# Gated delta-rule attention, across stage: a ScalarE copy of the quarters' sums, read by the fold in two halves in later slots

## The chip, the core and the metric

The kernel runs on one core of a Trainium2 chip. Five engines work side by side and meet at semaphores: TensorE (PE: matmuls, and PEld for its weight loads), VectorE (DVE), ScalarE (ACT), GpSimd (POOL) and SyncE (SP), which issues most DMAs. The metric is device time in microseconds; before the change the median of three runs is 7591.2 us.

## What is computed

A layer on x of 16 sequences x 512 tokens x 128 features, in float32: layer norm of (x + attention(x)), then layer norm of (x + mixture-of-experts(x)). The change is in the attention, a recurrence over the tokens with a state of 64x64 for each sequence, each of 8 heads and each of 8 modes m:

```
def step(S, inp):
    q_t, k_t, v_t, b_g, b_beta = inp
    S = S * jnp.exp(b_g)[..., None, None]
    kv = jnp.einsum('mbhk,mbhkv->mbhv', k_t, S)
    dv = (v_t[None] - kv) * b_beta[..., None]
    S = S + k_t[..., :, None] * dv[..., None, :]
    o_t = jnp.einsum('mbhk,mbhkv->mbhv', q_t, S)
    return (S, o_t)
...
o = jnp.einsum('tmbhv,hm->bthv', ys, mode_w)
```

The output o is a sum over the modes with weights mode_w; it is then gated and projected.

## The kernel before

The program is a row of stages with a barrier behind each: token scalars, `within_chunks` (for every chunk of 32 tokens the matrices that don't depend on the state), `across_chunks` (the recurrence from chunk to chunk), the gate and projection, norms, routing, experts. The change touches `across_chunks` alone, L1093 to L1445. Sequence lengths are cut into NCH = 16 chunks of C = 32 tokens, so with B = 16 sequences there are TURNS = 256 turns, one after the other, each for one chunk of one sequence and all heads and modes. There is one `state` in SBUF: 128 partitions (2 x 64 keys), then LO = 4 modes, 8 heads, 64 values. HI = 2 and LO = 4 make the 8 modes; a mode lo is 2l + e, and e (E = 2 values, the lane) lies in the free dimension of `rest`.

A turn works through four quarters q of HQ = 2 heads. For a quarter:

- `read_state(n, q)` (L1255, PE, 16 matmuls): products of the state with the chunk's keys and queries into PSUM `p_h`, one set of two banks for all quarters. It waits for the load of `kq_in[q]`, for `added` (the state is up to date) and for `rest_ready` of the quarter before (`p_h` is free).
- `make_rest` (DVE): L1411 scales `p_h` in place, L1416 adds the values and writes `rest[q]`, a buffer of 128x512 for each quarter. Its rows of keys serve the solve; its rows of queries are the part of the output that comes from the state.
- `solve(n, q)` (L1272, PE): product with the chunk's triangular inverse into `p_u`; `copy_u(n, q)` (L1351, ACT) copies it to `u[q]`.
- `update(n, q)` (L1287, PE): keys times `u[q]` into `p_m`; `add` (L1428, DVE) adds it to the state. Before that GpSimd has scaled the keys (L1385) and let the state decay (L1389), two quarters at a time.
- Once in a turn, for the chunk before: `read_out` (L1300, PE), the fold: 16 matmuls with a constant matrix `fold` as weights and `rest` of all quarters moving, 128x128 each, into `p_o`, first e = 0 and then e = 1; and `add_out` (L1311, PE), called the values' product here: 16 matmuls of `p_in` with `u` on top in `p_o`. `copy_o` (ACT, L1356) copies `p_o` out, waits for its own copy and issues the DMA to `oo` (L1358) on ScalarE's own queue.

Every engine runs its instructions in program order; nothing reorders them, and what stands behind a waiting instruction waits too. TensorE's order is written out by hand in `turn(n, first)` (L1313): read 0, fold, solve 3 and update 2 of the chunk before, read 1, values' product, solve 0, update 3 of the chunk before, read 2, solve 1, update 0, read 3, solve 2, update 1. A slot q is what runs from read q to the next read. ScalarE's order is copy_o, then copy_u for quarters 0 to 3 (L1362). VectorE's: L1411, L1416 and L1428 for each quarter; its L1416 of quarter 0 waits until the fold of the chunk before has read `rest` (`folded`, L1414). SyncE loads the next turn's data in the order of `step`: `kq_in` 0, `t_in` 1, `kq_in` 1, `p_in` (waits for `out_done`, the values' product), values, gates, keys, decay, `kq_in` 2, `t_in` 0, `kq_in` 3.

Of the kernel before, what the change touches and what calls it, by code (L numbers as in the profile page):

```python
# [14 lines left out]
H, DK, M = 8, 64, 8  # L15
N_TOK = B * T
P = 128
# [1075 lines left out]
def across_chunks(nc, a, s):  # L1093
    with ExitStack() as ctx:
        def sb(name, shape):
            return ctx.enter_context(nc.sbuf_tensor("ac_" + name, shape, F32))
# [10 lines left out]
        def four(name):  # L1107
# [14 lines left out]
        state = sb("state", [P, LO, H, DK])  # L1122
        rest = [sb(f"rest{q}", [P, HI, E, HQ, DK]) for q in range(4)]
        u = [sb(f"u{q}", [P, HI, HQ, DK]) for q in range(4)]
        o_out = sb("o_out", [P, 2 * DK])
# [5 lines left out]
        k_loaded, g_loaded, decay_loaded, v_loaded = (two(x) for x in ("k_loaded", "g_loaded", "decay_loaded", "v_loaded"))  # L1131
        products, scaled, rest_ready, u_done, u_copied = (
            sem(x) for x in ("products", "scaled", "rest_ready", "u_done", "u_copied"))
        keys_scaled, updated, added, decayed, folded, out_done, o_copied, o_stored = (
# [101 lines left out]
        def _(pe):  # L1236
# [55 lines left out]

            def read_out(n):

                wait(rest_ready, n * 4 + 4)
                wait(o_copied, n)
                for e in range(E):
                    for hi in range(HI):
                        for q in range(4):
                            last = pe.matmul(p_o[C * q:C * q + C, 0:2 * DK], fold[:, :],  # L1300
                                             rest[q][:, hi, e, :, :].rearrange("p h v -> p (h v)"),
                                             start=hi == 0 and e == 0, stop=False, tile_position=(0, C * q), skip_group_check=True)
                last.then_inc(folded, 1)

            def add_out(n):
                wait(p_loaded, n * 16 + 16)
                wait(u_copied, n * 4 + 4)
                for h in range(HQ):
                    for hi in range(HI):
                        for q in range(4):  # L1310
                            last = pe.matmul(p_o[C * q:C * q + C, DK * h:DK * h + DK],  # L1311
                                             p_in[:, q * CQ + h * HI + hi, :], u[q][:, hi, h, :],
                                             start=False, stop=hi == HI - 1,  # L1313
                                             tile_position=(0, C * q), skip_group_check=True)
                last.then_inc(out_done, 1)

            def turn(n, first):
                before = None if first else n - 1
                read_state(n, 0, first)
                if not first:  # L1320
                    read_out(before)
                    solve(before, 3)
                    update(before, 2)
                read_state(n, 1, first)
                if not first:
                    add_out(before)
                solve(n, 0)
                if not first:
                    update(before, 3)
                read_state(n, 2, first)  # L1330
                solve(n, 1)
                update(n, 0)
                read_state(n, 3, first)
                solve(n, 2)
                update(n, 1)

            turn(0, True)
            with pe.Fori(1, TURNS) as n:
                turn(n, False)
            read_out(TURNS - 1)  # L1340
            solve(TURNS - 1, 3)
            add_out(TURNS - 1)

        @block.scalar
        def _(act):
            def copy_u(n, q, first=False):
                act.wait_ge(u_done, n * 4 + (q + 1))
                if not first:
                    act.wait_ge(updated, n * 4 + (q - 3))
                    act.wait_ge(out_done, n)  # L1350
                act.activation(u[q][:, :, :, :].rearrange("p i h v -> p (i h v)"), p_u[:, 0:HI * HQ * DK], ACT.Copy).then_inc(u_copied, 1)  # L1351

            def copy_o(n):
                act.wait_ge(out_done, n + 1)
                act.wait_ge(o_stored, n * 16)
                act.activation(o_out[:, :], p_o[:, 0:2 * DK], ACT.Copy).then_inc(o_copied, 1)  # L1356
                act.wait_ge(o_copied, n + 1)
                act.dma_start(s["oo"][bass.ds(n, 1)].rearrange("o p c -> p (o c)"), o_out[:, :]).then_inc(o_stored, 16)  # L1358

            for q in range(4):  # L1360
                copy_u(0, q, True)
            with act.Fori(1, TURNS) as n:  # L1362
                copy_o(n - 1)
                for q in range(4):
                    copy_u(n, q)
            copy_o(TURNS - 1)
            act.wait_ge(o_stored, 16 * TURNS)
# [31 lines left out]
        def _(ve):  # L1399
            ve.wait_ge(cleared, 3)  # L1400

            def make_rest(n, r, p, q):
# [10 lines left out]
                if q == 0:  # L1413
                    ve.wait_ge(folded, n)  # L1414
                v = v_in[p][:, q * HQ:q * HQ + HQ, :].rearrange("p h v -> p (h v)").unsqueeze(1)
# [804 lines left out]
```

## Time and profile before

| | |
|---|---|
| median of three runs | 7591.2 us (7582.18 to 7592.61) |
| the profiled execution's own time | 7585.73 us |
| its span | 7583.9 us |
| TensorE matmuls busy | 5343.7 us (70%) |
| VectorE busy | 6004.5 us (79%) |
| ScalarE busy | 2239.9 us (30%) |
| GpSimd busy | 2913.1 us (38%) |
| across stage: first to last output copy | 4044.4 to 6658.5 us |

A view of the trace either counts busy time in a stretch, or sums up waits and who ended them, or lists instructions in order of time. In such a list a row of matmuls joins neighbours of the same line ("x32": a float32 matmul of this kernel shows as two records), so the start of the next row, not the end of its own, tells what it took of TensorE's time.

### The profile page before, as it was taken

The page shows a single profiled execution, that of the slowest core. Times are in us where ns is not written, and L with a number is a line of the kernel's source. Part 1 is how long each engine was busy: PE and PEld are TensorE (multiplying, and loading weights), DVE is VectorE, ACT ScalarE, POOL GpSimd, SP SyncE. Part 2 cuts the span into 40 slices and gives each one's busy share as a digit, 9 for nine tenths or more (in the row PEclk, how much of TensorE's full clock was granted, in tenths as well). Part 3 has the DMA queues.
Part 4 walks back from the last instruction along what each step waited for, and adds up shares of the span by engine and source line. Part 5 has one row for each costly group of instructions (what it writes and reads, how often), then busy time and mean ns, then how long its engine had stood idle before and what let it go on. Part 6 is the DMA issues. An engine that isn't in the chain of part 4 may idle for free. (4 is left out here: it accounts for less than half of the span.)

```text
span 7583.9 us, 394517 instructions
## 1 busy us (share of the span) xinstructions
PE 5343.7 (70%) x157557; PEld 3912.7 (52%) x157557; DVE 6004.5 (79%) x8206; ACT 2239.9 (30%) x4511; POOL 2913.1 (38%) x1841
## 2 busy tenths in 40 slices
PE   6756666666666666666656888888888888863760
PEld 3344444444444444444435777777777777742440
DVE  6658999999999999999996777777777777745323
ACT  4453333433334334333431111111111111121220
POOL 4312222222222222222214555555555555503436
PEclk9877777777777777777778999999999999996885
DMA  2286666666666666666656777777777777731010
GB/s 71 89 295 176 192 186 187 192 192 186 186 192 192 181 191 192 187 180 189 186 148 183 226 229 228 228 228 228 227 229 229 227 229 228 228 114 49 11 49 25
DMA packets 1526204, 1362.29 MB, mean 180 GB/s; under 512 B 483556, under 2 KB 1260416, under 8 KB 1521968
## 3 DMA queue, kind: packets, MB, share of 16 engines
q1 hardware_dynamic: 1338672, 1196.61, 53.9%
q10 hardware_dynamic: 179200, 161.51, 6.7%
q0 software_dynamic: 8192, 2.75, 0.2%
q14 instruction: 107, 0.88, 0.0%
q8 instruction: 33, 0.54, 0.0%
HBM read 736.32 MB, written 638.19 MB: 181 GB/s over the span
## 5 line engine op out<-in xcount | busy, mean ns | idle before, releaser
L971 POOL TENSOR_TENSOR wc_k_sum<-wc_part_k 128x1024 f32<-128x1024 f32 x256 | 598.0, 2357 | 2664.4 <-DVE wc_part_k L992 2664.4
L1389 POOL TENSOR_TENSOR ac_state<-ac_state,ac_decay 128x1024 f32<-128x1024 f32 x512 | 989.5, 1933 | 805.0 <-PE ac_p_h L1255 805.0
L1255 PE MATMUL ac_p_h<-ac_state,ac_kq_in 64*64 64x64 f32 x32768 | 729.3, 227 | 391.9 <-DVE ac_rest L1416 303.3
L1351 ACT ACTIVATE ac_u<-ac_p_u 128x256 f32<-128x256 f32 x1024 | 393.6, 384 | 1779.3 <-PE ac_p_u L1272 1619.5
L1411 DVE TENSOR_TENSOR ac_p_h<-ac_p_h,ac_g_in 128x512 f32<-128x512 f32 x1024 | 716.7, 700 | 244.1 <-PE ac_p_h L1255 192.1
L1255 PEld LDWEIGHTS ac_p_h<-ac_state,ac_kq_in 64*64 64x64 f32 x32768 | 616.4, 137 | 504.3 <-issue 503.8
L1050 DVE TENSOR_TENSOR wc_ea<-wc_ea,wc_s_tmp 128x120 f32<-128x120 f32 (+14 forms) x960 | 816.9, 851 | 33.1
L1046 DVE TENSOR_TENSOR wc_s_tmp<-wc_ea 128x120 f32<-128x120 f32 (+14 forms) x960 | 815.4, 849 | 29.8
L1416 DVE TENSOR_TENSOR ac_rest<-ac_p_h,ac_v_in 128x512 f32<-128x512 f32 x1024 | 708.2, 692 | 155.1 <-PE ac_p_o L1300 128.7
L696 PE MATMUL wc_p_x<-wc_x_q,wc_now_q 128*128 128x256 f32 x1024 | 485.5, 629 | 480.5 <-DVE wc_part_k L992 480.1
L1428 DVE TENSOR_TENSOR ac_state<-ac_state,ac_p_m 128x512 f32<-128x512 f32 x960 | 654.9, 682 | 186.8 <-PE ac_p_m L1287 186.8
L1272 PE MATMUL ac_p_u<-ac_rest,ac_t_in 32*32 32x64 f32 x32768 | 673.2, 219 | 5.9 <-issue 1.4
L992 DVE TENSOR_TENSOR wc_part_k<-wc_p_x,wc_k_tab 128x1024 f32<-128x1024 f32 x512 | 590.1, 1214 | 89.2 <-issue 65.0
L1385 POOL TENSOR_TENSOR ac_k_s<-ac_k_in,ac_g_in 128x512 f32<-128x512 f32 x512 | 533.4, 1042 | 321.3 <-DMA ac_decay<-sd 319.1
L740 PE MATMUL wc_p_t<-wc_ident,wc_k_sum 128*128 128x128 f32 x2048 | 401.7, 329 | 346.1 <-ACT wc_k_nat L857 345.3
L992 DVE TENSOR_TENSOR wc_part_q<-wc_p_x,wc_q_tab 128x1024 f32<-128x1024 f32 x512 | 591.0, 1217 | 30.4 <-issue 28.0
L696 PEld LDWEIGHTS wc_p_x<-wc_x_q,wc_now_q 128*128 128x128 f32 x1024 | 291.5, 312 | 626.7 <-issue 581.4
L740 PEld LDWEIGHTS wc_p_t<-wc_ident,wc_k_sum 128*128 128x128 f32 x2048 | 260.1, 163 | 643.1 <-issue 643.1
L1272 PEld LDWEIGHTS ac_p_u<-ac_rest,ac_t_in 32*32 32x32 f32 x32768 | 514.5, 106 | 131.5 <-issue 65.6
L726 PE MATMUL wc_p_kk<-wc_kq_t 64*32 64x64 f32 x32768 | 437.0, 257 | 171.5 <-DVE wc_p_form L1029 155.6
L726 PEld LDWEIGHTS wc_p_kk<-wc_kq_t 64*32 64x32 f32 x32768 | 390.9, 120 | 285.1 <-issue 285.1
L1287 PE MATMUL ac_p_m<-ac_u,ac_k_s 32*64 32x64 f32 x32704 | 501.6, 229 | 8.7 <-issue 1.2
(242 smaller groups left out, 8371.8 us busy)
## 6 DMA issues: line engine op xcount, KB each, us to landing
qd<-wc_kq_t SPq DMA_DIRECT2D x256, 1024.0 KB, 5.9
ac_kq_in<-qd SPq DMA_DIRECT2D x1024, 256.0 KB, 3.9
kd<-wc_k_nat ACTq DMA_DIRECT2D x128, 1024.0 KB, 7.6
ac_k_in<-kd SPq DMA_DIRECT2D x256, 512.0 KB, 4.2
od<-wc_p_form SPq DMA_DIRECT2D x128, 512.0 KB, 3.7
td<-wc_t_form SPq DMA_DIRECT2D x128, 512.0 KB, 7.1
ac_t_in<-td SPq DMA_DIRECT2D x1024, 64.0 KB, 3.3
ac_p_in<-od SPq DMA_DIRECT2D x256, 256.0 KB
```

Source lines behind the costliest of these rows:

```text
L696: last = pe.matmul(p_x[u][:, x, :, :].rearrange("p b t -> p (b t)"), now[:, x, u, :], x_in[:, :, :].rearrange("p b t -> p (b t)"), start=T ...
L726: last = pe.matmul(p_kk[C * lo:C * lo + C, hi, b, :, :].rearrange("p x t -> p (x t)"), kq_t[u][rows, b, lo, 0, :], kq_t[u][rows, b, lo, :, ...
L740: last = pe.transpose(p_t[:, P * i:P * i + P], k_sum[u][:, half * 4 + i, :, :].rearrange("p l t -> p (l t)"), ident[:, :])
L992: last = ve.tensor_tensor(part[u][x][:, :, :, :], p_x[u][:, x, :, :].unsqueeze(2).broadcast_to([P, GB, LO, C]), table[:, x, h, :, :].unsqu ...
L1046: own.did(ve.tensor_tensor(step, e[:, i + 1:C, :, i:i + 1].broadcast_to([P, below, LO, i]), e[:, i:i + 1, :, 0:i].broadcast_to([P, below, ...
L1050: own.did(ve.tensor_tensor(rest, rest, step, ALU.subtract))
L1255: last = pe.matmul(p_h[2 * C * l:2 * C * l + 2 * C, hi, at:at + DK], kq_in[q][rows, h, lo, :, :].rearrange("p x t -> p (x t)"), state[rows ...
L1272: last = pe.matmul(p_u[C * lo:C * lo + C, at:at + DK], t_in[q // 2][rows, e, q % 2 * CQ + h * HI + hi, :], rest[q][rows, hi, e, h, :], sta ...
L1389: po.tensor_tensor(part, part, decay[p][:, heads, :].rearrange("p h l -> p l h").unsqueeze(3) .broadcast_to([P, LO, 2 * HQ, DK]), ALU.mult ...
L1411: ve.tensor_tensor(by_row, by_row, per_row.unsqueeze(3).broadcast_to([P, HI, E * HQ, DK]), ALU.mult).then_inc(scaled, 1)
L1416: ve.tensor_tensor(rest[q][:, :, :, :, :].rearrange("p i e h v -> p i e (h v)"), read.rearrange("p i (e x) -> p i e x", e=E), v.unsqueeze( ...
L1428: ve.tensor_tensor(part, part, p_m[:, :, 0:HQ * DK], ALU.add).then_inc(added, 1)
```

## The change

ScalarE gets a new instruction for each quarter, `keep(n, q)`: it copies `rest[q]` (128x512) to a new buffer `kept[q]` in SBUF. The fold now reads `kept`, not `rest`, and is cut in two by lane: `read_out(n, e)` does the 8 matmuls of one e. On TensorE the values' product moves to slot 0, behind solve 3 and update 2 of the chunk before, and opens the sum in `p_o`; the half folds stand at the ends of slots 1 and 2. ScalarE's order is now: keep 2 and keep 3 of the chunk before, copy_u 3 of the chunk before, copy_u 0, copy_u 1, copy_o of the chunk before, keep 0, copy_u 2, keep 1. Its turn 1 is written out ahead of the loop. VectorE's first sum of a turn waits for the four copies of the chunk before and no longer for the fold. The output copy waits for both half folds. No matmul is added or taken away.

```diff
+        kept = [sb(f"kept{q}", [P, HI, E, HQ * DK]) for q in range(4)]
...
             def add_out(n):
                 wait(p_loaded, n * 16 + 16)
                 wait(u_copied, n * 4 + 4)
+                wait(o_copied, n)
...
-                                             start=False, stop=hi == HI - 1,
+                                             start=hi == 0 and h == 0, stop=False,
...
+            def read_out(n, e):
+
+                if e == 0:
+                    wait(rest_kept, n * 4 + 4)
+                for hi in range(HI):
+                    for q in range(4):
+                        last = pe.matmul(p_o[C * q:C * q + C, 0:2 * DK], fold[:, :],
+                                         kept[q][:, hi, e, :],
+                                         start=False, stop=hi == HI - 1 and e == E - 1, tile_position=(0, C * q), skip_group_check=True)
+                last.then_inc(folded, 1)
+
-            def turn(n, first):
+            def turn(n, first=False):
                 before = None if first else n - 1
                 read_state(n, 0, first)
                 if not first:
-                    read_out(before)
                     solve(before, 3)
                     update(before, 2)
+                    add_out(before)
                 read_state(n, 1, first)
-                if not first:
-                    add_out(before)
                 solve(n, 0)
                 if not first:
                     update(before, 3)
+                    read_out(before, 0)
                 read_state(n, 2, first)
                 solve(n, 1)
                 update(n, 0)
+                if not first:
+                    read_out(before, 1)
                 read_state(n, 3, first)
...
+            def keep(n, q):
+                act.wait_ge(rest_ready, n * 4 + (q + 1))
+                act.wait_ge(folded, n * 2)
+                act.activation(kept[q][:, :, :, :].rearrange("p i e x -> p (i e x)"),
+                               rest[q][:, :, :, :, :].rearrange("p i e h v -> p (i e h v)"), ACT.Copy).then_inc(rest_kept, 1)
+
             def copy_o(n):
-                act.wait_ge(out_done, n + 1)
+                act.wait_ge(folded, n * 2 + 2)
...
+            def turn(n, first=False):
+                if not first:
+                    keep(n - 1, 2)
+                    keep(n - 1, 3)
+                    copy_u(n - 1, 3)
+                for q in range(2):
+                    copy_u(n, q, first)
+                if not first:
+                    copy_o(n - 1)
+                keep(n, 0)
+                copy_u(n, 2, first)
+                keep(n, 1)
...
-                    ve.wait_ge(folded, n)
+                    ve.wait_ge(rest_kept, n * 4)
```

How the instructions stand. TensorE in slots 0 and 1 of the loop's turn, before: the fold (L1300) first, the values' product (L1311) in slot 1.

```order
L1255 MATMUL ac_p_h<-ac_state,ac_kq_in 64x64 x16
L1241 ISA
L1300 MATMUL ac_p_o<-ac_rest,ac_fold 32x128 x16
L1241 REGISTER_ALU
L1272 MATMUL ac_p_u<-ac_rest,ac_t_in 32x64 x16
L1241 ISA
L1287 MATMUL ac_p_m<-ac_u,ac_k_s 64x64 x16
L1241 REGISTER_ALU
L1255 MATMUL ac_p_h<-ac_state,ac_kq_in 64x64 x16
L1241 ISA
L1311 MATMUL ac_p_o<-ac_u,ac_p_in 32x64 x16
```

The same place now: the product is L1301, and the first half fold is L1313.

```order
L1256 MATMUL ac_p_h<-ac_state,ac_kq_in 64x64 x16
L1242 ISA
L1242 REGISTER_ALU
L1273 MATMUL ac_p_u<-ac_rest,ac_t_in 32x64 x16
L1242 ISA
L1288 MATMUL ac_p_m<-ac_u,ac_k_s 64x64 x16
L1242 ISA
L1301 MATMUL ac_p_o<-ac_u,ac_p_in 32x64 x16
L1242 REGISTER_ALU
L1256 MATMUL ac_p_h<-ac_state,ac_kq_in 64x64 x16
```

The fold has left slot 0, and the product stands there behind the update. Slots 1 to 3 now, from the second read on:

```order
L1273 MATMUL ac_p_u<-ac_rest,ac_t_in 32x64 x16
L1242 REGISTER_ALU
L1288 MATMUL ac_p_m<-ac_u,ac_k_s 64x64 x16
L1313 MATMUL ac_p_o<-ac_kept,ac_fold 32x128 x8
L1242 REGISTER_ALU
L1256 MATMUL ac_p_h<-ac_state,ac_kq_in 64x64 x16
L1273 MATMUL ac_p_u<-ac_rest,ac_t_in 32x64 x16
L1242 ISA
L1288 MATMUL ac_p_m<-ac_u,ac_k_s 64x64 x16
L1313 MATMUL ac_p_o<-ac_kept,ac_fold 32x128 x8
```

Each half fold stands behind the update of its slot and ahead of the next read. ScalarE's loop before, from the output copy on (one `copy_u` row for each quarter):

```order
L1356 ACTIVATE ac_o_out<-ac_p_o 128x128
L1358 ISA
L1358 DMA oo<-ac_o_out 128x128
L1347 ISA
L1349 REGISTER_ALU
L1351 ACTIVATE ac_u<-ac_p_u 128x256
```

And now, the end of the loop's body, from the output copy on; the body begins with two more copies of `kept` and the copy of `u3`:

```order
L1365 ACTIVATE ac_o_out<-ac_p_o 128x128
L1367 ISA
L1367 DMA oo<-ac_o_out 128x128
L1358 REGISTER_ALU
L1359 ACTIVATE ac_kept<-ac_rest 128x512
L1350 REGISTER_ALU
L1352 REGISTER_ALU
L1354 ACTIVATE ac_u<-ac_p_u 128x256
L1359 ACTIVATE ac_kept<-ac_rest 128x512
```

The output copy with its DMA issue has moved from the head of the turn to the place behind `copy_u` 1, and four copies of `rest` stand between it and `copy_u` 3.

## Rows read from the trace of the kernel before

**Rows 1.** Busy us of each engine in the stage: columns of the first line.

```profile
core 0: us, PE busy (x) PEld busy (x) DVE busy (x) ACT busy (x) POOL busy (x), PEclk, DMA share, GB/s
4100.00:6600.00 2500.00, 2137.63 (x109471) 1766.15 (x109468) 1974.85 (x2933) 443.55 (x1222) 1444.23 (x978) 0.98 0.76 228
```

**Rows 2.** Waits of 4100 to 6600 us: who, for whom, us in total, times, longest.

```profile
PE ac_p_h L1255 <- DVE ac_rest L1416: 287.0, 488, 0.6
...
DVE ac_rest L1416 <- PE ac_p_o L1300: 120.9, 244, 1.2
```

**Rows 3.** VectorE in order of time, one turn: start us, us, idle before.

```profile
5417.69 0.70 DVE L1411 TENSOR_TENSOR ac_p_h<-ac_p_h,ac_g_in 128x512 f32<-128x512 f32 x1 [0.30 <-PE ac_p_h L1255]
5418.78 0.69 DVE L1416 TENSOR_TENSOR ac_rest<-ac_p_h,ac_v_in 128x512 f32<-128x512 f32 x1 [0.39 <-PE ac_p_o L1300]
...
5420.62 0.70 DVE L1411 TENSOR_TENSOR ac_p_h<-ac_p_h,ac_g_in 128x512 f32<-128x512 f32 x1
...
5423.10 0.70 DVE L1411 TENSOR_TENSOR ac_p_h<-ac_p_h,ac_g_in 128x512 f32<-128x512 f32 x1
...
5425.42 0.70 DVE L1411 TENSOR_TENSOR ac_p_h<-ac_p_h,ac_g_in 128x512 f32<-128x512 f32 x1 [0.31 <-PE ac_p_h L1255]
...
5427.75 0.70 DVE L1411 TENSOR_TENSOR ac_p_h<-ac_p_h,ac_g_in 128x512 f32<-128x512 f32 x1 [0.30 <-PE ac_p_h L1255]
```

**Rows 4.** TensorE's matmuls in order of time, the same turn.

```profile
5417.56 1.08 PE L1300 MATMUL ac_p_o<-ac_rest,ac_fold 128*32 128x128 f32 x32
5418.57 0.65 PE L1272 MATMUL ac_p_u<-ac_rest,ac_t_in 32*32 32x64 f32 x32
5419.23 0.49 PE L1287 MATMUL ac_p_m<-ac_u,ac_k_s 32*64 32x64 f32 x32
5419.87 0.69 PE L1255 MATMUL ac_p_h<-ac_state,ac_kq_in 64*64 64x64 f32 x32
5420.50 0.65 PE L1311 MATMUL ac_p_o<-ac_u,ac_p_in 128*32 128x64 f32 x32
5421.16 0.65 PE L1272 MATMUL ac_p_u<-ac_rest,ac_t_in 32*32 32x64 f32 x32
...
5422.35 0.69 PE L1255 MATMUL ac_p_h<-ac_state,ac_kq_in 64*64 64x64 f32 x32
5422.97 0.65 PE L1272 MATMUL ac_p_u<-ac_rest,ac_t_in 32*32 32x64 f32 x32
5423.63 0.49 PE L1287 MATMUL ac_p_m<-ac_u,ac_k_s 32*64 32x64 f32 x32
5424.67 0.69 PE L1255 MATMUL ac_p_h<-ac_state,ac_kq_in 64*64 64x64 f32 x32 [0.54 <-DVE ac_rest L1416]
...
5426.99 0.69 PE L1255 MATMUL ac_p_h<-ac_state,ac_kq_in 64*64 64x64 f32 x32 [0.63 <-DVE ac_rest L1416]
```

**Rows 5.** The output copy: all of them, and two that follow each other in ScalarE's order.

```profile
L1356 ACT ACTIVATE ac_o_out<-ac_p_o x256: 277/278/278, 4044.4 to 6658.5; 128x128 f32<-128x128 f32 x128
...
5399.74 0.28 ACT L1356 ACTIVATE ac_o_out<-ac_p_o 128x128 f32<-128x128 f32 x1 [1.63 <-PE ac_p_o L1311]
...
5411.20 0.28 ACT L1356 ACTIVATE ac_o_out<-ac_p_o 128x128 f32<-128x128 f32 x1 [1.52 <-PE ac_p_o L1311]
```

**Rows 6.** The turn between these: TensorE's read of quarter 0, and a stretch's granted clock.

```profile
5405.44 1.13 PE L1255 MATMUL ac_p_h<-ac_state,ac_kq_in 64*64 64x64 f32 x32 [0.63 <-DVE ac_rest L1416]
...
5406.00:5407.00 1.00, 1.00 (x35) 0.85 (x32) 0.38 (x1) 0.00 (x0) 0.00 (x0) 0.50 0.78 250
```

**Rows 7.** ScalarE in order of time, in the turn of rows 3.

```profile
5419.29 0.38 ACT L1351 ACTIVATE ac_u<-ac_p_u 128x256 f32<-128x256 f32 x1 [2.82 <-PE ac_p_u L1272]
5421.30 0.28 ACT L1356 ACTIVATE ac_o_out<-ac_p_o 128x128 f32<-128x128 f32 x1 [1.63 <-PE ac_p_o L1311]
...
5422.32 0.38 ACT L1351 ACTIVATE ac_u<-ac_p_u 128x256 f32<-128x256 f32 x1 [0.74 <-PE ac_p_m L1287]
```

**Rows 8.** ScalarE in the stage before, two instructions back to back.

```profile
2011.18 0.61 ACT L839 ACTIVATE wc_now_k<-wc_w_k 128x512 f32<-128x512 f32 x1
2011.70 0.58 ACT L857 ACTIVATE wc_k_nat<-wc_p_t 128x512 f32<-128x512 f32 x1
```

**Rows 9.** GpSimd in order of time, the turn's end: scaled keys, then the decay.

```profile
5428.44 1.04 POOL L1385 TENSOR_TENSOR ac_k_s<-ac_k_in,ac_g_in 128x512 f32<-128x512 f32 x1 [1.04 <-DMA ac_decay<-sd]
5430.73 1.93 POOL L1389 TENSOR_TENSOR ac_state<-ac_state,ac_decay 128x1024 f32<-128x1024 f32 x1 [1.25 <-PE ac_p_h L1255]
```

More of the change, by code:

```diff
@@ L1131, in across_chunks @@
         k_loaded, g_loaded, decay_loaded, v_loaded = (two(x) for x in ("k_loaded", "g_loaded", "decay_loaded", "v_loaded"))
-        products, scaled, rest_ready, u_done, u_copied = (
-            sem(x) for x in ("products", "scaled", "rest_ready", "u_done", "u_copied"))
+        products, scaled, rest_ready, rest_kept, u_done, u_copied = (
+            sem(x) for x in ("products", "scaled", "rest_ready", "rest_kept", "u_done", "u_copied"))
         keys_scaled, updated, added, decayed, folded, out_done, o_copied, o_stored = (
@@ L1291, in update @@
                 last.then_inc(updated, 1)
[L1293 to L1303, printed above, removed]
             def add_out(n):
@@ L1338, in _ @@
             with pe.Fori(1, TURNS) as n:
-                turn(n, False)
-            read_out(TURNS - 1)
+                turn(n)
             solve(TURNS - 1, 3)
             add_out(TURNS - 1)
+            for e in range(E):
+                read_out(TURNS - 1, e)
         @block.scalar
@@ L1358, in copy_o @@
                 act.dma_start(s["oo"][bass.ds(n, 1)].rearrange("o p c -> p (o c)"), o_out[:, :]).then_inc(o_stored, 16)
[L1360 to L1365, printed above, removed]
+            def turn(n, first=False):
[10 more added lines that the diff above has]
+                keep(n, 1)
+            turn(0, True)
+            turn(1)
+            with act.Fori(2, TURNS) as n:
+                turn(n)
+            keep(TURNS - 1, 2)
+            keep(TURNS - 1, 3)
+            copy_u(TURNS - 1, 3)
             copy_o(TURNS - 1)
```

## The prediction, written before the result was known

> **What bounds the kernel now.** I read the stretches first: in the across stage no engine is full, VectorE is busy 1975 of 2500 us and TensorE 2138 [rows 1]. A stage like that is bound by a ring of engines waiting for each other, so the waits come next: TensorE's reads of the state wait for VectorE's sums, and VectorE's sums wait for the fold, about once in a turn [rows 2]. The order of one turn then gives the ring. There is one set of PSUM banks p_h for four quarters, so every quarter goes: read on TensorE, scaling on VectorE (L1411), sum into `rest` (L1416), and only then the next read. I measure a quarter (a slot below) from one scaling to the next: 2.93 us for slot 0 (5417.69 to 5420.62), 2.48 for slot 1, 2.32 for slot 2, 2.33 for slot 3; the turn is 10.06 [rows 3]. VectorE never has more than three instructions of 0.7 us in a slot.
>
> What sets each length is on TensorE [rows 4]. In slots 2 and 3 TensorE has time over: its next read waited 0.54 and 0.63 us for `rest`. So 2.32 is the length of the ring alone, and the floor of any slot. In slot 0 the fold stands between the read and the solve and takes 1.01 us (5417.56 to 5418.57); TensorE then reads without a pause, so its own work of 2.93 is the bound. The wait of 0.39 of VectorE for the fold [rows 3] lies beside that work. In slot 1 the values' product takes 0.66 (5420.50 to 5421.16) and TensorE is again without a pause. So 0.61 + 0.16 us of a turn are TensorE work that found no room beside the ring, while 1.17 us of pauses stand in slots 2 and 3.
>
> The page's time fits: the output copy runs 256 times from 4044.4 to 6658.5 us, 10.25 us a turn [rows 5]. The rest above 10.06 is clock. The granted clock is 0.98 over the stage [rows 1]; in the stretch 5406 to 5407 it is 0.50, the 1.2 GHz level [rows 6], and that turn took 11.46 us, copy to copy, 1.40 more than the others [rows 5]. TensorE's read at the fall had just waited 0.63 us [rows 6]: the fall came at the end of the two pauses of slots 2 and 3. Half the clock for (1 - 0.98)/0.5 = 4% of 2614 us is 105 us; at some 3.5 us for a fall these are 30 falls, 30 x 1.40 = 42 us.
>
> **The change, part by part.** The fold's 16 matmuls leave slot 0 and come back as 8 in slot 1 and 8 in slot 2; the product moves from slot 1 to slot 0. TensorE's work is the same in all, but it fills pauses.
> - Slot 0: 2.93 - 1.01 + 0.66 = 2.58 us. The product ends there behind ScalarE's copy of u3. By the rows that copy starts 0.72 us after the solve (5418.57 to 5419.29) and takes 0.38 [rows 4, 7], 1.10 in all, while the solve and the update of quarter 2 take 0.66 and about 0.6 (5418.57, 5419.23, 5419.87): covered by some 0.1 us, if ScalarE is free. If that cover went, all that is late there makes the turn longer.
> - Slot 1: 2.48 - 0.66 + half of 1.01 = 2.33, just above the floor.
> - Slot 2: read, solve and update take 5422.35 to 5424.12, 1.77 us; with 0.51 for the half fold and 0.12 up to the next read it is 2.40 [rows 4]. Its pause of 0.54 goes; TensorE is late by 0.08 instead.
> - Slot 3: unchanged, 2.33, with its pause.
> The sum is 9.64, 0.42 less than 10.06; over 255 turns 107 us. The waits of VectorE's state sums (L1428) shorten, since updates come earlier, but the ring didn't wait for them.
>
> The price is on ScalarE: four copies of 128x512 a turn, and in order. No row shows this copy in this stage. The nearest is the weights' copy of 128x512 from SBUF to SBUF: 0.61 us long, but the next instruction starts after 0.52 [rows 8]. I take 0.52, since the instructions in question stand back to back in the same way. In throughput that is nothing: 4 x 0.52 beside some 1.8 us of old work in 9.6. What counts is the order. With the third read (quarter 2) as 0: the half fold ends at 0.62 + 0.66 + 0.55 + 0.58 = 2.41; the output copy follows 0.15 later (5421.15 to 5421.30) at 2.56; with its DMA issue it holds ScalarE for 1.02 (5421.30 to 5422.32) [rows 7], to 3.58. Now queued behind it: keep 0, the copy of u2, keep 1, keep 2, keep 3, the copy of u3. With 0.52 for a keep and 0.31 for the copy of u2, keep 3 starts at 5.45 and ends at 6.06, and the copy of u3 can start at 5.97. The next turn starts at 2.40 + 2.33 = 4.73. The copy of u3 is wanted at 4.73 + 0.62 + 0.72 = 6.07: 0.10 us of slack. VectorE's first sum of the next turn, which now waits for all four keeps in place of the fold, is wanted at 4.73 + 0.75 + 0.73 = 6.21; keep 3 is there at about 6.15, and slot 0 leaves 0.26 more over the floor. The copy of u2 comes 0.35 late, and only the update of the next slot 0 needs it. So I cost the copies at nothing, with a cover of a tenth of a microsecond. The Trainium skill ("ScalarE: Activation LUTs", section "What ACT_TABLE_LOAD costs") has 186 ns plus 0.833 ns for each element of a row for such an ACTIVATE, and about 93 ns of overlap back to back: 0.61 and 0.52, and the trace agrees with both.
>
> DMA: the load of p_in waits for the product, which now ends a slot earlier, so the queue gets to the later loads a little sooner. GpSimd waits 1.04 us a turn for the decay load and then 1.2 more for the read [rows 9]; that second wait is the slack as turns shorten, so a turn 0.42 shorter costs nothing. The DMA engines were busy 0.76 of the time at 228 GB/s; they go to 0.76 x 10.25 / 9.64 = 0.81. The end of the stage has the same work in another order: nothing.
>
> **The clock.** Before the fall there were two pauses of 0.54 and 0.63 with 2.3 us between their ends. The first goes away. What is left is one pause of about 0.6 in a turn, and TensorE came through such a pause alone in every turn (the pause of slot 3 stands in all of them, the fall in one of eight). That the second pause is what makes the difference is my reading, not a row. I expect the falls in this stage to go: another 42 us. Bounds: none go (0), all go (42), or a new pause (a late copy of u3) joins the old one and there are twice as many (-42). The first and the last hold if TensorE pauses in slot 0.
>
> Sum: 7585.7 (profiled run) - 107 - 42 = 7437; the median of the three runs shown is 5.5 us above that run, so 7442 there.
>
> **Rivals.**
> 1. The shorter turn, but the falls stay: 7591 - 107 = 7484. For it: what makes the clock fall isn't in the rows, only what came before it.
> 2. ScalarE is late by a little. If each of the five instructions between the DMA issue and the copy of u3 takes its full length (0.61, 0.38) and not its pitch, the chain is 5 x 0.09 = 0.45 later, less the slack of 0.10: slot 0 is 0.35 longer and the turn 9.99. That saves 0.07 x 255 = 18 us: 7573 if the falls stay, 7531 if they go. In between lies all from 7484 upwards. Against it: [rows 8].
> 3. Slower than before: the same chain at a higher price. If each of these five also pays the 0.15 us that the output copy pays after its releaser [rows 4, 7], the chain is 5 x 0.24 = 1.2 later, slot 0 grows by 1.1, the turn is 10.74: +0.68 x 255 = 173 us, 7764. It decides from a lateness of 0.42 us past the slack on, since this is all that the move saves. Against it: each of their releasers has long been done when they come up, and the copy behind the weights' one had a wait too.
> 4. The moved work doesn't fall into the pauses as costed. If the floor held in every slot the turn would be 9.28, 0.78 less: 7591 - 199 - 42 = 7350. If the half folds each pay an extra switch of 0.12 and slot 0 another, the turn is 10.0: 7576 with the falls.
>
> **How the numbers follow.** Forecast, both parts: 0.42, 7410 to 7460. Rival 1: 0.17. Rival 2, up to a lateness of 0.35: 0.22. Rival 3: 0.07. Rival 4 to the good side: 0.05, to the bad: 0.07. The range from 7395 to 7550 leaves out rival 3, the far ends of rivals 2 and 4, some 0.2. A measurement of this kernel can tell 0.2%, 15 us, from no change. Faster by more: the forecast, rival 1, nearly all of 2, the good half and most of the bad half of 4, 0.88; slower: rival 3, 0.07; the rest, 0.05.
>
> **What would show it.** The distance of scalings in the changed trace: 2.58, 2.33, 2.40, 2.33. No pause of TensorE before the read of quarter 3, some 0.6 before that of quarter 0. No row of 0.50 clock between 4100 and 6500, and a stage clock of 1.00. ScalarE: four copies of 0.61 at a pitch of 0.52, and the copy of u3 starting 0.72 after its solve; if it starts later, rival 2 or 3 holds, and VectorE's first sum names the keep as its releaser. The prediction is wrong if slot 0 is above 2.7, if slots 1 or 2 are above 2.5, or if GpSimd's state product comes late and an update waits for keys.

## The result, and the profile after

The changed kernel takes 7532.5 us (median of ten runs, 7511.9 to 7559.4) against 7586.5 for the kernel before (ten runs; the 7591.2 above is the median of the first three of them): ratio 0.9931, 95% interval 0.9918 to 0.9944. It is faster, but by 54 us and not by 149: 7442 was forecast, with a range of 7395 to 7550. The range holds the median, but of the forecast gain only a third came. The runs also scatter more than before (47 us against 10).

The profiled execution has a span of 7527.4 us. VectorE in order of time, one turn that nothing disturbed (start us, us, idle before), to be read against [rows 3]:

```profile
5429.08 0.70 DVE L1434 TENSOR_TENSOR ac_p_h<-ac_p_h,ac_g_in 128x512 f32<-128x512 f32 x1 [0.31 <-PE ac_p_h L1256]
...
5431.78 0.70 DVE L1434 TENSOR_TENSOR ac_p_h<-ac_p_h,ac_g_in 128x512 f32<-128x512 f32 x1 [0.68 <-PE ac_p_h L1256]
...
5434.10 0.70 DVE L1434 TENSOR_TENSOR ac_p_h<-ac_p_h,ac_g_in 128x512 f32<-128x512 f32 x1 [0.30 <-PE ac_p_h L1256]
...
5436.43 0.70 DVE L1434 TENSOR_TENSOR ac_p_h<-ac_p_h,ac_g_in 128x512 f32<-128x512 f32 x1 [0.30 <-PE ac_p_h L1256]
...
5438.75 0.70 DVE L1434 TENSOR_TENSOR ac_p_h<-ac_p_h,ac_g_in 128x512 f32<-128x512 f32 x1 [0.31 <-PE ac_p_h L1256]
```

Slots of 2.70, 2.32, 2.33 and 2.32 us, a turn of 9.67 where the sum said 9.64. So the ring in its new order comes close to what was worked out. But many turns are longer than this one. TensorE's matmuls in slots 0 and 1 of the turn ahead of it, then (behind the dots) slot 1 of the undisturbed turn; against [rows 4]:

```profile
5418.61 0.65 PE L1273 MATMUL ac_p_u<-ac_rest,ac_t_in 32*32 32x64 f32 x32
5419.28 0.49 PE L1288 MATMUL ac_p_m<-ac_u,ac_k_s 32*64 32x64 f32 x32
5420.04 0.65 PE L1301 MATMUL ac_p_o<-ac_u,ac_p_in 128*32 128x64 f32 x32 [0.27 <-ACT ac_u L1354]
5420.68 0.69 PE L1256 MATMUL ac_p_h<-ac_state,ac_kq_in 64*64 64x64 f32 x32
5422.10 0.65 PE L1273 MATMUL ac_p_u<-ac_rest,ac_t_in 32*32 32x64 f32 x32 [0.73 <-DMA ac_t_in<-td]
...
5431.03 0.69 PE L1256 MATMUL ac_p_h<-ac_state,ac_kq_in 64*64 64x64 f32 x32
5431.73 0.65 PE L1273 MATMUL ac_p_u<-ac_rest,ac_t_in 32*32 32x64 f32 x32
5432.31 0.49 PE L1288 MATMUL ac_p_m<-ac_u,ac_k_s 32*64 32x64 f32 x32
5432.72 0.65 PE L1313 MATMUL ac_p_o<-ac_kept,ac_fold 128*32 128x128 f32 x16
5433.35 0.69 PE L1256 MATMUL ac_p_h<-ac_state,ac_kq_in 64*64 64x64 f32 x32
```

In the first of the two turns the solve of slot 1 stands 0.73 us still, for the load of `t_in` 0. That wait is in no row of the kernel before. The waits of the stage, 4200 to 6300 us (who, for whom, us in total, times, longest):

```profile
PE ac_p_u L1273 <- DMA ac_t_in<-td: 48.5, 74, 1.3
PE ac_p_u L1273 <- issue: 12.1, 46, 0.4
```

74 of some 212 turns waited for the load, 46 more for a little that the view puts down to nobody (they fall to 8 where the load is issued earlier, below). From the engine's counts (2538 VectorE instructions, three in a slot and twelve in a turn, so 211.5 turns in 2100 us) the mean turn is 9.93, 0.26 above the undisturbed one.

SyncE's row of loads in the turn between those two solves shows why. From one issue to the next SyncE takes some 0.65 us, the `t_in` pair is the eighth and ninth issue behind `kq_in` 1, and `kq_in` 1 waits for the read of quarter 1:

```profile
5421.74 0.35 SPq L1161 DMA_DIRECT2D ac_kq_in<-qd  x1
5422.44 0.35 SPq L1174 DMA_DIRECT2D ac_p_in<-od  x1
5423.31 0.80 SPq L1181 DMA_DIRECT2D ac_v_in<-vd  x2
5424.52 0.35 SPq L1185 DMA_DIRECT2D ac_g_in<-gd  x1
5425.06 0.35 SPq L1186 DMA_DIRECT2D ac_k_in<-kd  x1
5425.73 0.33 SPq L1189 DMA_DIRECT2D ac_decay<-sd  x1
5426.40 0.33 SPq L1161 DMA_DIRECT2D ac_kq_in<-qd  x1
5427.06 0.91 SPq L1168 DMA_DIRECT2D ac_t_in<-td  x2
```

From `kq_in` 1 to `t_in` 0 are 5.32 us. In the kernel before it was the same row and the same length, 5.33 us:

```profile
5420.94 0.35 SPq L1160 DMA_DIRECT2D ac_kq_in<-qd  x1
...
5426.27 0.91 SPq L1167 DMA_DIRECT2D ac_t_in<-td  x2
```

What differs is when the load is wanted. In the kernel before, the solve that needs it started at 5431.22, 4.95 us after that issue. In the changed kernel it started 4.67 us after the issue in the turn that wasn't held up (5427.06 to 5431.73); in the turn ahead, SyncE issued the pair at 5417.03 and the solve was due at 5421.37, 4.34 us later. The time from issue to landing of one load, for both halves of `t_in` together (us, min/median/max, 4200 to 6300 us), in the kernel before and then in the changed one:

```profile
DMA to landing us min/median/max: 2.7/3.3/4.5
...
DMA to landing us min/median/max: 2.7/3.6/4.9
```

The second load of the pair is issued some 0.55 us behind the first, so it lands about 4.2 us after the pair's start at the median, and over 5 at the worst. That is often too late for 4.34 and rarely for 4.95. So a second ring has closed: read of quarter 1, SyncE's issues, the transfer, the solve behind the next read of quarter 1. In the kernel before that solve came 0.66 us later in its slot, behind the product, and the turn was longer.

The clock. The falls of one turn in eight are gone: in the stretch below the granted clock is 1.00 where it was 0.98 [rows 1]. One long spell has come instead, from about 6387 to 6439 us, at the 1.2 GHz level all through (columns as in [rows 1]):

```profile
4200.00:6300.00 2100.00, 1837.94 (x94737) 1489.20 (x94741) 1682.11 (x2538) 821.48 (x1902) 1250.86 (x846) 1.00 0.78 235
6400.00:6430.00 30.00, 29.06 (x933) 23.48 (x927) 16.64 (x24) 8.00 (x18) 11.73 (x8) 0.50 0.51 161
```

TensorE's row at its start is the longest wait for `t_in` of the stage:

```profile
6387.00 0.74 PE L1273 MATMUL ac_p_u<-ac_rest,ac_t_in 32*32 32x64 f32 x32 [1.36 <-DMA ac_t_in<-td]
```

Two waits nearly as long, 1.31 us at 4379.4 and 1.30 us at 5015.5, had no low clock behind them, so the length of the wait alone doesn't decide. Four turns there took 15.69, 14.53, 14.58 and 12.83 us (distances of the scalings of quarter 1), 19 us over 4 x 9.67; the first includes its wait. The prediction had named "No row of 0.50 clock between 4100 and 6500" as a sign of being right; this spell breaks it. The stage from first to last output copy, against [rows 5]:

```profile
L1365 ACT ACTIVATE ac_o_out<-ac_p_o x256: 277/278/280, 4041.2 to 6602.2; 128x128 f32<-128x128 f32 x128
```

2561.0 us, 53 less than 2614.1, which is nearly the whole gain of this execution (56.5 us of span). ScalarE's order of one turn, against [rows 7] and [rows 8]:

```profile
5426.17 0.28 ACT L1365 ACTIVATE ac_o_out<-ac_p_o 128x128 f32<-128x128 f32 x1 [0.65 <-PE ac_p_o L1313]
...
5427.07 0.63 ACT L1359 ACTIVATE ac_kept<-ac_rest 128x512 f32<-128x512 f32 x1 [0.61 <-ACT ac_o_out L1365]
5427.60 0.37 ACT L1354 ACTIVATE ac_u<-ac_p_u 128x256 f32<-128x256 f32 x1
5427.87 1.66 ACT L1359 ACTIVATE ac_kept<-ac_rest 128x512 f32<-128x512 f32 x3
5429.67 0.39 ACT L1354 ACTIVATE ac_u<-ac_p_u 128x256 f32<-128x256 f32 x1
```

The copies have a pitch of 0.53 (three in 1.66 us), and the copy of u3 starts 0.72 us after its solve (5428.95), which is what it did before: ScalarE isn't late, by a margin of 0.14 us (the last `kept` copy ends at 5429.53).

### The profile page after: what moved, and what is told of

It reads as the page before. It is cut to its first block and busy times, and to the rows that moved or that the text cites. A ratio compares the mean times of both kernels' runs of the same rounds, so it can differ in the third digit from the quotient of the medians.

```text
span 7527.4 us, 396808 instructions
## 1 busy us (share of the span) xinstructions
PE 5362.7 (71%) x157557; PEld 3890.8 (52%) x157557; DVE 5974.0 (79%) x8206; ACT 2769.0 (37%) x5535; POOL 2916.8 (39%) x1841
## 5 line engine op out<-in xcount | busy, mean ns | idle before, releaser
L1359 ACT ACTIVATE ac_kept<-ac_rest 128x512 f32<-128x512 f32 x1024 | 585.4, 621 | 158.9 <-ACT ac_o_out L1365 158.9
```

## The experiments

The theory after this, T: the changed ring runs at 9.67, and the missing gain is the load of `t_in` 0, through TensorE's waits for it and through the clock that falls behind a long one. Rivals: S, ScalarE's copies make the copy of u3 late, and the load only shows where; D, the DMA engines as a whole are the limit, so another load comes late if this one is early. The kernel before was measured beside each experiment, with medians of 7586.9 to 7587.9, so times can be compared across the experiments to about a microsecond, apart from their own scatter.

**The load much earlier.** SyncE issues `t_in` 0 ahead of the keys:

```diff
 def load_rest(at, p, first=False, steady=True):
     ...
+    if not first and steady:
+        load_t(at, 0)
     sp.dma_start(k_in[p]...
 ...
 def step(now, after, p):
     ...
     load_kq(after, 2)
-    load_t(after, 0)
     load_kq(after, 3)
```

> The changed kernel, but SyncE issues the two loads of t_in 0 for the next turn ahead of the 512 KB load of the keys, about 2 us earlier, where it stood behind the keys, the decay and kq_in 2. Theory T (what the turn lost against the sum of 9.64 us is TensorE's wait for t_in 0 in slot 1, about 0.25 us a turn, and the long spell of low clock that began behind such a wait): the wait goes, the turn is 9.67 throughout, the time falls by 64 us for the waits and up to 20 us for the spell, to 7450 to 7470. Rival S (ScalarE's late copy of u3 is the loss, the load is only where it shows): no change, 7520 to 7545. Rival D (the DMA engines are near their limit, so another transfer will come late in its place, the keys or the decay): GpSimd waits longer for the decay load and updates wait for keys; 7500 to 7550.

7480 us (7466 to 7493), ratio 0.9864 (0.9845 to 0.9883), so 52 us less than the changed kernel. The waits for `t_in` are gone from the list of waits, most turns are 9.67 and the stage had no spell of low clock between 4100 and 6500. The time ends above the forecast, though: of the turns some 50 still took 0.1 to 0.8 more, and GpSimd's wait for the decay load, now issued two issues later, more than doubled (196 us in 149 waits in the changed kernel). TensorE's reads have a wait for VectorE's state sums that the changed kernel hasn't:

```profile
POOL ac_k_s L1409 <- DMA ac_decay<-sd: 451.5, 200, 3.1
...
PE ac_p_h L1257 <- DVE ac_state L1452: 15.5, 26, 0.8
```

T holds, and D's sign, another load late in its place, is there too. That the late decay load is what makes the state sums late fits their order, but wasn't tested alone.

**The load a little earlier.** One line moved: `t_in` 0 ahead of `kq_in` 2.

```diff
-                load_kq(after, 2)
                 load_t(after, 0)
+                load_kq(after, 2)
                 load_kq(after, 3)
```

> The changed kernel with that same line: t_in 0 ahead of kq_in 2, 0.65 us earlier, everything else of the change as it is. T: the undisturbed turn of 9.67 stays, most of the waits for t_in and the long spells of low clock behind them go; 255 x 0.22 = 56 us and some 10 to 20 us of clock: 7450 to 7475. If 0.65 us is too little, waits of up to 0.6 us stay in some turns: 7475 to 7500.

7458 us (7449 to 7469), ratio 0.9829 (0.9813 to 0.9846): 74 us from one line. Its waits of 4200 to 6300 us:

```profile
PE ac_p_u L1273 <- DMA ac_t_in<-td: 2.7, 4, 1.0
```

Four waits instead of 74, and no low clock between 4100 and 6500. As forecast by T, and better than the larger move; here TensorE doesn't wait for the state sums, though GpSimd's wait for the decay is up too, to 305 us.

**The same line in the kernel before**, as a control.

> The kernel before with one line of SyncE's order changed: the two loads of t_in 0 ahead of kq_in 2. A control. The kernel before shows no wait of TensorE for t_in, so theory T expects no change, 7580 to 7595 (ratio 0.999 to 1.001). If this order helps whatever the kernel, 30 us or more come off here too, and the gain of the earlier loads said nothing about the change.

7591.7 us, ratio 1.0003 (0.9994 to 1.0013): nothing. The order of these loads was no matter before the change; the change made it one.

**The load later.** The same loads behind `kq_in` 3:

```diff
                 load_kq(after, 2)
-                load_t(after, 0)
                 load_kq(after, 3)
+                load_t(after, 0)
```

> The changed kernel with the loads of t_in 0 behind kq_in 3, about 1.8 us later than in it: a dose in the bad direction. T: every turn now waits for them in slot 1, about 1.0 to 1.6 us, turns of 10.9 us and more, 7780 to 7900, and so slower than before; with such pauses in each turn the clock falls may come back as well. If the load is not what paces the turn, the time stays within 20 us of 7530.

7852.5 us (7826 to 7864), ratio 1.0339 (1.0318 to 1.036): 320 us more than the changed kernel. The size was forecast, but its make-up wasn't. T had expected a wait of 1.0 to 1.6 us in every turn. The waits themselves are 76 us in the stretch; most of the rest is clock:

```profile
PE ac_p_u L1273 <- DMA ac_t_in<-td: 76.2, 74, 2.1
...
4200.00:6300.00 2100.00, 1833.72 (x82620) 1484.43 (x82623) 1483.41 (x2214) 720.57 (x1658) 1090.19 (x738) 0.85 0.67 205
```

A mean clock of 0.85 is half clock for 30% of the stretch, 630 us; turns at half clock took 14.5 us. The 2214 VectorE instructions are 184.5 turns, which at 9.67 us would take 1784 us; of the 316 us above that, 76 are the waits, and 630 us of turns of 14.5 instead of 9.67 are an estimated 210. A turn at half clock leaves more time between the issue and the solve, which fits the waits being few. This late load cost more by the clock than by the wait.

**The product back in slot 1**, loads untouched; the half folds stand at the ends of slots 0 and 2. The first half fold now opens the sum in `p_o`, and the wait for the output copy goes with it (these lines are left out here):

```diff
                     update(before, 2)
-                    add_out(before)
+                    read_out(before, 0)
                 read_state(n, 1, first)
+                if not first:
+                    add_out(before)
                 solve(n, 0)
                 if not first:
                     update(before, 3)
-                    read_out(before, 0)
```

> The changed kernel, but the values' product goes back to slot 1, ahead of the solve, and the half folds stand at the ends of slots 0 and 2. Nothing is changed in the loads. T: the solve of slot 1, the user of t_in 0, comes 0.66 us later in its slot again, so the wait for the load nearly goes; the slots are 2.93-1.01+0.51=2.43, 2.48, 2.40, 2.33, a turn of 9.64 and 7440 to 7475. S: slot 0 no longer waits for the copy of u3 either, so S expects 9.64 plus unchanged load waits of 0.25: about 7515. If T is wrong about the product's move, the load wait stays at 0.2 us a turn.

7446.9 us (7435 to 7459), ratio 0.9818 (0.9802 to 0.9835). The undisturbed turn is 9.45, better than the 9.64 worked out: slot 0 is at the floor of 2.32 and not at 2.43. A half fold costs less than half of 1.01: by TensorE's rows it starts 0.42 us behind the update's start and the next read comes 0.61 to 0.62 later, 0.43 more than the 0.61 of an update followed by a read. The waits for the load are 21.2 us in 38 instead of 48.5 in 74, though the turn is shorter: the 0.66 us that the product takes ahead of the solve are slack for the load. That is T's forecast, though not all of the waits went, and S's number (7515) is out.

**Both: product in slot 1, and the one line.**

> The kernel with the product back in slot 1 (half folds at the ends of slots 0 and 2), and SyncE issues the two loads of t_in 0 ahead of kq_in 2, 0.65 us earlier, nothing else moved. T: the undisturbed turn stays at 9.45 and the waits of 0.1 to 0.5 us that still stood in half of its turns go, 0.15 x 255 = 35 us: 7405 to 7420 against 7447 without this. Rival D (some other load comes late instead): kq_in 2, now 0.9 us later, or the decay holds TensorE or GpSimd up and it stays at 7440 to 7460.

7397.5 us (7393 to 7401), ratio 0.9752 (0.9736 to 0.9768), the best of all, 135 us below the changed kernel and 8 below the forecast of 7405 to 7420. The list of waits has none of TensorE for `t_in` any more. One turn of VectorE's scalings:

```profile
4959.89 0.70 DVE L1435 TENSOR_TENSOR ac_p_h<-ac_p_h,ac_g_in 128x512 f32<-128x512 f32 x1 [0.30 <-PE ac_p_h L1256]
...
4962.24 0.70 DVE L1435 TENSOR_TENSOR ac_p_h<-ac_p_h,ac_g_in 128x512 f32<-128x512 f32 x1 [0.34 <-PE ac_p_h L1256]
...
4964.57 0.70 DVE L1435 TENSOR_TENSOR ac_p_h<-ac_p_h,ac_g_in 128x512 f32<-128x512 f32 x1 [0.30 <-PE ac_p_h L1256]
...
4967.05 0.70 DVE L1435 TENSOR_TENSOR ac_p_h<-ac_p_h,ac_g_in 128x512 f32<-128x512 f32 x1
...
4969.37 0.70 DVE L1435 TENSOR_TENSOR ac_p_h<-ac_p_h,ac_g_in 128x512 f32<-128x512 f32 x1 [0.30 <-PE ac_p_h L1256]
```

Three slots near the floor (2.35, 2.33, 2.32), and 2.48 for the one with the product. The DMA engines are 0.81 busy at 246 GB/s here, more than in the changed kernel (0.78 at 235), so rival D, a limit of the DMA engines as a whole, doesn't explain the changed kernel's loss.

**ScalarE's store taken out of the way.** The output copy's DMA is issued behind the copy of u3 of the next turn:

```diff
             def copy_o(n):
                 ...
                 act.activation(o_out[:, :], p_o[:, 0:2 * DK], ACT.Copy).then_inc(o_copied, 1)
+
+            def store(n):
                 act.wait_ge(o_copied, n + 1)
                 act.dma_start(s["oo"][bass.ds(n, 1)]...
...
                     copy_u(n - 1, 3)
+                    if stored:
+                        store(n - 2)
```

> The changed kernel, but ScalarE issues the DMA of the output copy one turn later, behind the copy of u3, so that it no longer stands ahead of the four copies. ScalarE's chain is 0.7 us shorter and TensorE's wait of 0.27 us for the copy of u3 in slot 0 goes: slot 0 falls from 2.70 to 2.5 or less. S: all of that shows, 0.15 to 0.25 us a turn, 7470 to 7495. T: slot 0 is shorter, but the load of t_in 0 is awaited longer by most of it, since SyncE's row of loads does not move: 7510 to 7535.

7512.3 us (7498 to 7536), ratio 0.991 (0.9886 to 0.9934). ScalarE now sat idle ahead of the copy of u3, and the product began when it began before:

```profile
5429.94 0.38 ACT L1354 ACTIVATE ac_u<-ac_p_u 128x256 f32<-128x256 f32 x1 [0.25 <-PE ac_p_u L1273]
...
5420.98 0.65 PE L1301 MATMUL ac_p_o<-ac_u,ac_p_in 128*32 128x64 f32 x32 [0.27 <-ACT ac_u L1354]
```

Slot 0 did not shrink: the turn is 9.67 as before. Rival S falls, and so does the part of the expectation that both theories shared, that the 0.27 us would go. Its waits for `t_in` are fewer (32.1 us in 50), which would account for some of the 20 us that it is faster; why they are fewer these runs don't tell, and the intervals of the two ratios overlap. It has a spell of low clock too, 37 us long, behind its longest wait for the load (1.38 us at 5699.05).

**The waits ahead of the product.** Where do the 0.27 us come from, then? The product starts 0.33 us after the copy's end (5429.67 + 0.39 to 5430.39), while at the end of the stage in the kernel before, the one place where it waits for that copy, it was 0.14. There are three waits in a row there:

```diff
                 wait(p_loaded, n * 16 + 16)
-                wait(u_copied, n * 4 + 4)
                 wait(o_copied, n)
+                wait(u_copied, n * 4 + 4)
```

> The changed kernel with one thing turned round: ahead of the values' product TensorE waits for the output copy first and for ScalarE's copy of u3 last, instead of the other way. In the changed kernel the product started 0.33 us after that copy's end; in the kernel before, where this wait was the last, 0.14. If the waits behind it cost that, the product starts 0.33 - 0.1 = 0.2 us or so after the copy, slot 0 falls from 2.70 to 2.55 and the undisturbed turn from 9.67 to 9.55. Theory T (the load of t_in 0 paces a good part of the turns) gives back most of it: 7505 to 7530. If the load did not pace them, 7500 or less. If the order does not matter, 9.67 and 7530.

7507 us (7493 to 7514), ratio 0.9898 (0.9882 to 0.9915), inside T's range. The undisturbed turn is 9.59 and TensorE's wait 0.19 instead of 0.27: here the order of the two waits was worth 0.08 us. That is two thirds of the 0.12 expected (9.55); 0.25 of the 0.33 remains without a cause, and the load still made TensorE wait 53.1 us in 82 waits, so that the gain of 0.08 x 255 = 20 us is about what came through.

**The copies alone**, in the kernel before; nobody reads the copies:

> The kernel before with ScalarE's four copies of the sums added (nobody reads them) and VectorE's first sum of a turn waiting for them besides the fold; TensorE's order, the fold and the product are those of before. It prices the copies by themselves. My sum costs them at nothing: 7580 to 7600. If a copy takes time from another engine, instructions of VectorE or TensorE get longer and the time rises by 255 x 4 x the lengthening; 7620 and more would mean 0.03 us or more for each.

7584.9 us against 7587.9, ratio 0.9997 (0.9988 to 1.0007). The turn is 10.07 to 10.08 instead of 10.06, and the clock falls in about as many turns as before (29 and 31). The copies cost nothing that shows in the time.

**Both half folds in slot 1**, in the kernel with the one line moved:

```diff
                     update(before, 3)
                     read_out(before, 0)
+                    read_out(before, 1)
...
                 update(n, 0)
-                if not first:
-                    read_out(before, 1)
```

> The kernel of the run before it in this set (changed kernel, t_in 0 ahead of kq_in 2), with both half folds at the end of slot 1 and none in slot 2. TensorE's work is the same, but slot 2 has its pause back. Slot 1 grows by the second half, about 0.5 us, to 2.83; the turn is 2.70 + 2.83 + 2.33 + 2.32 = 10.18. My reading of the clock (falls need both pauses, of slots 2 and 3): rows of clock 0.50 of 3.4 us come back in the stage, about one in eight turns, 30 of them at 1.4 us: 7610 to 7630. If the falls went for another reason (the load on ScalarE, the shorter turn), the clock stays up and it is 7570 to 7590.

7606.1 us (7596 to 7621), ratio 1.0024 (1.0014 to 1.0034), against 7458 for the same kernel with the halves apart, and 4 us under the forecast of 7610 to 7630. The slots give a turn of 10.06, 0.12 less than worked out. TensorE pauses in slots 2 and 3 again, and the low clock is back:

```profile
5318.45 0.69 PE L1256 MATMUL ac_p_h<-ac_state,ac_kq_in 64*64 64x64 f32 x32 [0.55 <-DVE ac_rest L1438]
...
5320.78 0.69 PE L1256 MATMUL ac_p_h<-ac_state,ac_kq_in 64*64 64x64 f32 x32 [0.64 <-DVE ac_rest L1438]
...
4200.00:6300.00 2100.00, 1801.54 (x90996) 1493.53 (x90982) 1610.79 (x2438) 789.78 (x1828) 1200.08 (x813) 0.96 0.76 226
5384.00:5389.00 5.00, 4.96 (x152) 4.33 (x156) 2.77 (x4) 0.38 (x1) 2.71 (x2) 0.50 0.53 169
```

The falls are rarer than in the kernel before (22 against 31 in the stage) but longer, some 10 us each, and a turn with one takes 13.6 to 13.9 us. The one of the last row begins with the read at 5381.16, behind pauses of 0.55 and 0.64 us. ScalarE's copies and the product's place are those of the kernel without falls, so these aren't what made the falls go. But putting the halves together gives back the pause of slot 2 and also the turn of 10.06. Which of the two the falls need, this run doesn't tell apart: the reading with the two pauses is borne out, not shown.

## Why the prediction was half right

- The bound and the ring: right. The shortest slots are 2.32 to 2.33 us in every order shown here.
- Slots: 2.58, 2.33, 2.40, 2.33 worked out; 2.70, 2.32, 2.33, 2.32 measured, 9.64 against 9.67. Slot 0 is 0.12 longer because the product starts 0.33 us after the end of the copy of u3 and not at once; 0.08 of it is the wait for the output copy behind the wait for u3, which the change adds and I passed over. At 2.70 it stands on the edge of what the prediction had called wrong ("above 2.7"). Slot 2 is 0.07 shorter, since the half fold starts 0.42 us behind the update's start.
- ScalarE: right. The pitch is 0.53, the copy of u3 starts 0.72 after its solve, with 0.14 us over where the sum had a tenth, the copies alone cost nothing, and rivals 2 and 3 did not come about. Rival 2's figure with the falls gone, 7531, is next to the measured 7532.5 by chance: its lateness of ScalarE isn't there.
- The clock: half right. The falls of every eighth turn went, and they come back when both halves stand in slot 1. The bounds said that they would stay or double if TensorE pauses in slot 0; it pauses there 0.27 us in each turn, and they went. And the sum had no term for the long spell of low clock behind one wait for a load.
- The end: nothing there, right.
- The step that failed is the sentence on DMA, "the queue gets to the later loads a little sooner" and "a turn 0.42 shorter costs nothing". It looked at GpSimd's wait for the decay, and at the share of the DMA engines, and never at the load that the moved work had been shielding. The queue didn't get to the later loads sooner either: 5.32 us from `kq_in` 1 to `t_in` 0, 5.33 before. The product's 0.66 us stood ahead of the solve that reads `t_in` 0. By taking the product away the change asked for this load 0.66 us earlier in the slot, and by the shorter turn another 0.4 us earlier, about 1.0 in all, while SyncE's row of issues kept its length. The term that the sum had at nothing measured about 0.25 us a turn, 62 us over the stage, and the 19 us of the low clock behind one of the waits.
- The range: that it holds the median is luck. It was that wide for rival 1 and rival 2, falls that stay and a late ScalarE, and neither happened.

The account, in the profiled executions: the stage was to take 149 us less than 2614 and took 53 less, so 96 are missing; the parts below add up to 97. 8 us are the turn of 9.67 instead of 9.64 (0.03 x 255). 19 are the four turns of the long spell. 62 are the waits in the 248 turns that ran at full clock (9.92 on average, 0.25 over 9.67). The other 8 are in the first turns of the stage, where the low clock that the stage begins with lasted to 4083 us, against 4057 in the kernel before: the first three turns took 43.6 us, 14.6 over 9.67, where the first four of the kernel before were 6.2 over 10.06. Those 8 can't be put down to the change: in the control, the kernel before with one line of loads moved, that low clock lasted to 4075. With the load's place mended and nothing else, the kernel came to 7458, a gain of 129 us of the 149 forecast; so most of the rest of the sum stood.

The runs of the changed kernel scatter by 47 us, and the long spells may have a part in it: one costs 19 us, and the profiled executions of other kernels with waits for the load have spells of their own, 37 us long behind a wait of 1.38 (the store taken out of the way) and 3 us behind one of 1.40 (the waits turned round). But the kernels without such waits scatter by 8 us (product in slot 1 and the one line), by 20 (the one line, with four waits left) and by 27 (the load much earlier), in four runs each. What the scatter comes from wasn't shown.

## What to carry to other kernels

When work is moved away from ahead of an instruction, list everything that instruction waits for, loads too, and work out for each how much the moved work had been hiding; a wait that the trace shows nowhere may have had its slack in what is moved. A queue that issues its DMAs in order is an engine like any other: from the event that releases its first load to the landing of its last is a chain with a length of its own (5.3 us of issues here, before and after), and a shorter turn can run into it. Put first the load that is needed first, and check that in the kernel before, where it may make no difference at all.

## What the runs showed of the hardware that I had not expected

- A wait of 1.36 us of TensorE was followed by some 50 us at the 1.2 GHz level, although TensorE was 97% busy there (29.06 of 30 us) and its rows show no pause longer than 0.41 us until the clock was back. Waits of 1.31 and 1.30 us in the same execution were followed by no fall. With the load issued later the clock averaged 0.85. The falls in the kernel before lasted 3.4 us, those with both half folds in slot 1 some 10. What sets these lengths is open.
- One swap of two waits in TensorE's order, so that the one that comes true last stands last, was worth 0.08 us a turn (0.27 to 0.19).
- A half fold (8 matmuls, 16 records) costs 0.43 us behind an update, not half of the 1.01 that the whole fold takes in slot 0.
- The load of 64 KB landed 3.6 us after its issue at 235 GB/s (median; 2.7 to 4.9), a spread of over 2 us on one kind of load. In the kernel before it was 3.3 at 228 GB/s, and with `t_in` 0 ahead of `kq_in` 2 it was 3.1 at 241, so the rate alone doesn't set it. The rest of the load's ring was SyncE's 5.3 us of issuing.
